# A two-layer conditioned block: the loads and warm-ups ahead of the first tile are reordered

**Trace summary.** One profiled execution on the slowest core, in us unless ns is written; L12 is line 12 of the kernel. 1 busy time (PEld: TensorE's weight loads), 2 busy tenths in 40 slices (PEclk: granted clock), 3 DMA queues, 4 the chain that ended last, 5 costly groups with the idle time before them and its releaser, 6 DMA issues.

```text
span 565.1 us, 6998 instructions
## 1 busy us (share of the span) xinstructions
PE 556.9 (99%) x2452; PEld 460.6 (82%) x2452; DVE 487.6 (86%) x744; ACT 210.8 (37%) x350; POOL 75.7 (13%) x100
## 2 busy tenths in 40 slices
PE   8999999999999999999999999999999999999995
PEld 8788888888888888888888888888888888888874
DVE  4899999898987988889897997969979698797966
ACT  4971643224523145241453116332162313631240
POOL 0000014100330004200052000510006100060002
PEclk9999999999999999999999999999999999999999
DMA  8743120422013300243002230031300311003301
GB/s 238 250 133 109 37 75 0 143 41 80 0 68 83 97 15 0 84 139 99 14 1 101 50 111 1 0 112 37 111 0 0 113 38 38 0 1 112 75 0 74
DMA packets 29950, 37.86 MB, mean 67 GB/s; under 512 B 3030, under 2 KB 19414, under 8 KB 29030
## 3 DMA queue, kind: packets, MB, share of 16 engines
q1 hardware_dynamic: 29490, 37.53, 22.2%
q10 hardware_dynamic: 436, 0.02, 0.1%
HBM read 20.73 MB, written 8.42 MB: 52 GB/s over the span
## 4 chain that ended last, share of the span: by engine, by line
PE 97%; DVE 1%; issue 0%; ACT 0%; POOL 0%; POOLq 0%; DVEq 0%
PE psA L311 14%; PE psA L312 14%; PE psA L313 14%; PE psB L311 12%; PE psB L312 12%; PE psB L313 12%; PE psA L471 5%; PE psA L472 5%; PE psA L475 5%; PE psA L522 1%; DVE res L838 1%; PE psB L331 0%; PE psB L330 0%; PE psB L334 0%; DVE normed L838 0%
## 5 line engine op out<-in xcount | busy, mean ns | idle before, releaser
L805 POOL TENSOR_TENSOR res<-res,beta_b 128x512 f32<-128x512 f32 x28 | 51.3, 1861 | 392.1 <-DVE xs_sgs L841 392.1
L972 DVE TENSOR_TENSOR_SCAN tr<-decay,tr_last,tr 128x512 f32<-128x512 f32 x64 | 78.5, 1268 | 0.0
L627 ACT ACTIVATE cts<-tr 128x512 fp32r<-128x512 f32 x32 | 20.3, 634 | 95.0 <-DVE tr L979 94.8
L841 DVE TENSOR_TENSOR cts<-tr,cts 128x512 fp32r<-128x512 f32 x64 | 50.7, 793 | 5.8 <-ACT cts L627 5.8
L918 DVE TENSOR_TENSOR_SCAN tr<-decay,ctx_last,y 128x512 f32<-128x512 f32 x32 | 53.4, 1710 | 0.0
L471 PE MATMUL psA<-wout,xs_sgs 128*128 128x512 f32 x128 | 50.0, 391 | 0.2 <-ACT xs_sgs L699 0.2
L472 PE MATMUL psA<-wout,xs_sgs 128*128 128x512 f32 x128 | 49.8, 389 | 0.0
L650 ACT ACTIVATE th<-psA,half_b 128x512 f32<-128x512 f32 x24 | 16.6, 690 | 85.9 <-PE psA L313 85.9
L838 DVE SCALAR_TENSOR_TENSOR tr<-th,blend,mod 128x512 f32<-128x512 f32 x64 | 45.3, 749 | 1.1
L312 PE MATMUL psB<-xs_sgs,wl 128*128 128x512 f32 x116 | 45.1, 389 | 0.0
L311 PE MATMUL psB<-xs_sgs,wl 128*128 128x512 f32 x116 | 45.1, 389 | 0.0
(11 more groups left out here) (177 smaller groups left out, 1233.7 us busy)
## 6 DMA issues: line engine op xcount, KB each, us to landing
res<-normed SPq DMA_DIRECT2D x64, 128.0 KB, 2.7
out<-res SPq DMA_DIRECT2D x32, 256.0 KB, 2.0
xraw<-in_x_t SPq DMA_DIRECT2D x7, 1024.0 KB, 4.9
mod<-mod_rows SPq DMA_DIRECT2D x8, 512.0 KB, 3.7
xraw<-in_x_t SPq DMA_DIRECT2D x4, 256.0 KB, 5.4
res<-in_w_subj SPq DMA_DIRECT2D x4, 256.0 KB, 5.5
res<-in_w_g SPq DMA_DIRECT2D x4, 256.0 KB, 3.9
res<-in_w_temp SPq DMA_DIRECT2D x4, 256.0 KB, 3.5
```

What stands on the lines that cost most here:

```text
L627: act.activation(cts[:, tr_slot(c), HI], tr0[:, c % 2], ACT.Copy).then_inc(bl_hi, 1)
L805: pool.tensor_tensor(res[:, j], res[:, j], beta_b[:], ALU.add).then_inc(res_beta, 1)
L841: return dve.tensor_tensor(dst, a, bits(hi), ALU.subtract)
L972: dve.tensor_tensor_scan(buf, decay[:, 1 + d:2 + d].to_broadcast([P, N]), buf, tr_last[:, d, c:c + 1], ALU.mult, ALU.add).then_inc(trace, 1)
```

**Old kernel.**

| | before |
|---|---|
| median of 3 runs | 567.11 us (566.86 to 567.17) |
| the profiled execution, its time | 567.14 us |
| its span in the trace | 565.1 us |
| TensorE busy | 556.9 us (99%) |
| VectorE busy | 487.6 us (86%) |
| ScalarE busy | 210.8 us (37%) |
| DMA traffic in the first 20 us | 4.74 MB, mean 237 GB/s |

**Computes.**

```python
W = weight[subject_id]; b = bias[subject_id]
x = x + einsum('bnh,boh->bno', x, W) + b           # L0
ctx = causal_ema(x, tau_ctx)                       # L1 from here
wg = sigmoid(concat([x, ctx]) @ Wg.T + bg);  gated = x * wg
h1 = gelu(x @ Wn1.T + bn1);  mod = 0.5 + sigmoid(h1 @ Wn2.T + bn2)      # D = 2 columns
traces = [causal_ema(gated * mod[d], tau_raws[d]) for d in range(2)]
temporal = sum_d(traces[d] * softmax(blend, axis=0)[d])
out = (gelu(x @ Wsoma.T + bsoma) * sigmoid(temporal @ Wtemp.T + btemp)) @ Wout.T
x = x + layernorm(out) * gamma + beta
```

**Modification.** The first two x quarters go out on ScalarE's queue at once. SyncE's queue sends the first two weight slices, then x quarter and slice in turn for 2 and 3, and then the four small tables that ScalarE's queue had. ScalarE makes the first slice's high half in two parts: columns 128 to 511 as soon as the slice has landed, columns 0 to 127 once the identity is added; TensorE takes the column blocks in the order 1, 2, 3, 0. VectorE makes the first x quarter's low half before it waits for the first slice. There are 10 warm-ups instead of 14.

```diff
-WARM_UPS = 14
+WARM_UPS = 10
@@ SyncE
-            def load_x0(c):
-                sp.dma_start(xraw[:, c], x_t[0, :, c]).then_inc(x0_in[c], 16)
-
-            load_x0(0)
             sp.wait_ge(ids_in, 16)
...
-            for k in range(KT):
+            load_weight(0)
+            load_weight(1)
+            for k in range(2, KT):
+                sp.dma_start(xraw[:, k], x_t[0, :, k]).then_inc(x0_in[k], 16)
                 load_weight(k)
-                if k + 1 < KT:
-                    load_x0(k + 1)
+            sp.dma_start(vec[:], vecs).then_inc(small_in, 16)
+            sp.dma_start(sca[:], scal.partition_broadcast(P)).then_inc(small_in, 16)
+            sp.dma_start(w2raw[:], w_n2).then_inc(small_in, 16)
+            sp.dma_start(bn2[:], bn_2).then_inc(small_in, 16)
             load_weight(AT_N1)
@@ TensorE, first_subject_layer
                 for k in range(KT - 1):
-                    pe.wait_ge(w_hi, AT_L0 + k + 1)
                     pe.wait_ge(xl, k + 1)
-                    for o in range(KT):
+                    if k == 0:
+                        pe.wait_ge(w0_part, 1)
+                    for o in (1, 2, 3, 0):
+                        if o == (1 if k else 0):
+                            pe.wait_ge(w_hi, AT_L0 + k + 1)
@@ ScalarE
-            act.dma_start(vec[:], vecs).then_inc(small_in, 16)
-            act.dma_start(sca[:], scal.partition_broadcast(P)).then_inc(small_in, 16)
-            act.dma_start(w2raw[:], w_n2).then_inc(small_in, 16)
-            act.dma_start(bn2[:], bn_2).then_inc(small_in, 16)
+            for k in range(2):
+                act.dma_start(xraw[:, k], x_t[0, :, k]).then_inc(x0_in[k], 16)
...
             high_x0(0)
+            act.wait_ge(stage_in[0], 16)
+            act.activation(wl0[:, 0, HI, P:], stage[0][:, P:], ACT.Copy).then_inc(w0_part, 1)
             for k in range(KT):
-                split_weight(k)
+                if k == 0:
+                    act.wait_ge(diag_done, 1)
+                    act.activation(wl0[:, 0, HI, 0:P], stage[0][:, 0:P], ACT.Copy).then_inc(w_hi, 1)
+                else:
+                    split_weight(k)
@@ VectorE
             for k in range(KT):
+                if k == 0:
+                    x_low(0, (k,))
                 dve.wait_ge(stage_in[k], 16)
                 add_identity(stage[k], k)
-                x_low(0, (k,))
+                if k > 0:
+                    x_low(0, (k,))
                 split_weight(k)
                 if k == 1:
                     small_constants()
```

More of the change, by code:

```diff
@@ L139, in build @@
         diag_done = sem("diag_done")
+        w0_part = sem("w0_part")
         w_hi, w_lo = sem("w_hi"), sem("w_lo")
```

**Predicted.** TensorE was taken to bound the kernel, 99% busy. Tables landing at 11.9 plus a 5.2 us chain start the last slice at 17.1 instead of 15.9: +1.2 us, the early 0.9 used up, so 568.3 us, range 566.8 to 569.6.

**After the run.** New time over old: 1.0024, so close to no change.

The changed kernel takes 568.54 us (median, 568.06 to 570.16) against 567.39 us (566.86 to 567.89) for the kernel before: 1.15 us more, a ratio of 1.0024 with a 95% interval of 1.0017 to 1.0031. The profiled execution took 568.28 us with a span of 566.1 us (before: 567.14 and 565.1).

The account below looks back on a forecast made before the run.

Parts of the forecast that it names:

- The path it named: Late small tables hold VectorE's constants, then ScalarE's exponentials, table load and last weight's halves delay the last slice: +1.2 us.
- its sum: Start of the last slice's matmuls: tables at 11.9 plus 5.2 gives 17.1 instead of 15.9, +1.2 us.
- The gain at the start: TensorE's first real matmul, after fewer warm-ups and an earlier high half, near 6.7 instead of 7.53, some 0.9 us earlier.
- The tables' landing: Small tables on SyncE's queue behind 1.5 MB of x and weights would land at about 11.9 us.
- one slice less ahead of the tables: In the landing estimate, 0.7 us at 370 GB/s taken off w_n1's landing at 13.2.
- an earlier start: In the landing estimate, the x quarters starting earlier, 0.5 us taken off w_n1's landing at 13.2.
- From the first constant to the last slice: Chain through VectorE and ScalarE from the tables' presence to the last slice's matmuls, 5.2 us.
- The waits were called too short: TensorE's waits of about 1 us should be too short to lower its clock, which is 1.00 throughout.
- The strongest way to the other side: Tables land by 9.5 us, VectorE never waits, the whole 0.9 us gain stays: 566.2 us.

**Why the prediction was right.**

The prediction was 568.3 us in 566.8 to 569.6, and 568.54 was measured. The path it named is the one that set the time. Two terms inside its sum were off and cancelled each other. Its chance of 0.50 for a kernel slower by over 0.2% was a near thing: the ratio is 1.0024, with an interval from 1.0017.

- The main cause. VectorE builds its constants behind the second weight slice and needs four small tables for that. The change puts these tables behind all weights and two x quarters on SyncE's queue. VectorE waited 2.76 us for the last one and began at 11.96 us, where it had begun at 10.66 before. With the tables alone moved, the kernel before took 568.96 us instead of 567.50, the loss by itself. With the tables alone sent early, the changed kernel took 566.26 us instead of 568.54, and the kernel before took 567.43 beside it: without the late tables the change gains.
- The gain at the start was forecast as 0.9 us, the first matmul near 6.7. It came at 6.66 instead of 7.53, 0.87 us earlier. The size was right, but it isn't shown that the warm-ups and the earlier halves alone brought it: with only the tables moved, and all 14 warm-ups kept, the first matmul came at 6.69 too, and in the changed kernel with 14 warm-ups at 7.09. Each of these is one trace.
- The tables' landing was forecast at 11.9 us. The hidden layer's first weight had landed at 13.2 before; 0.7 us were taken off for one slice less ahead of the tables, and 0.5 us for an earlier start (which makes 12.0). VectorE went on at 11.96. Here luck helped: that weight itself landed near 12.1, 1.1 us earlier than before and not 0.5, and the last table, at 11.87, was only 0.2 to 0.3 us ahead of it and not 0.7.
- From the first constant to the last slice 5.2 us were forecast, as before. It was 16.91 - 11.96 = 4.95, since in the kernel before the last low half was done at 15.67, 0.2 us before TensorE came to it at 15.88. The last slice so started 1.03 us later, where 1.2 was forecast.
- What was missing in the sum, though it didn't harm it: the last slice is not where the delay is fixed. ScalarE and VectorE split four more weight slices right behind it and then the first layer's output, and TensorE waits for them at the hidden layer. Its first matmul starts 8.2 us after the first constant before and 8.1 after (18.89 - 10.66, 20.07 - 11.96), so it comes 1.18 us later, and that is the loss of 1.15 us. The same 8.1 us hold with the tables alone moved (12.35 to 20.47) and with 14 warm-ups (11.71 to 19.83). Four kernels, with hidden layers at 18.89, 19.83, 20.07 and 20.47, took 567.4, 568.42, 568.54 and 568.96 us: each adds its delay to the end. The 8.1 us hold only while the tables are late. With the tables sent early it was 8.5 us (9.20 to 17.68), and TensorE, which had no wait left, set the start itself.
- That this chain counts also showed where the prediction had no word for it. With the constants and the exponentials moved behind all four slices, TensorE did all slices without a wait, and the kernel still took 567.43 us, no less than before, where 566.4 had been expected. ScalarE's wait for the constants and its table load of 1.28 us then held up the hidden layer's weight, and the hidden layer started at 19.05. The Trainium skill, "ScalarE: Activation LUTs", section "What ACT_TABLE_LOAD costs", gives about 1283 ns for the load, and the trace agrees with 1.28 us; it adds some 1380 ns of draining, of which this chain shows nothing, since the next instruction starts at 14.98 in that run, 0.01 us behind the load's end.
- The waits were called too short to lower TensorE's clock. In the changed kernel's profile they are 0.49, 1.18 and 0.42 us, and the granted clock is 1.00 in each stretch of the first 20 us. That is right for this kernel's profile, but close to wrong: see the last section.
- The strongest way to the other side was that the tables land by 9.5 us and the time is 566.2. The run with the tables sent early is that case: constants at 9.20 without a wait, 566.26 us. Its price was right.
- Fewer warm-ups are not the cause: with 14 of them the changed kernel took 568.42 us.
- The later sending of the hidden layer's first weight and the ones behind it isn't either: that weight landed near 12.1 us instead of 13.2 although it was sent later. With the queues as changed and the constants late the loss was mostly gone, and with the tables alone moved the new idle time stood ahead of slices 2 and 3.

**What to carry to other kernels.**

A small transfer at the end of a queue can land late for its size, so it belongs where its first reader needs it: here an 8-byte table, queued behind 1.5 MB of which a part was still under way, took 4.5 us and turned a gain of about 1.1 us into a loss of as much. When loads are reordered, follow every one of them to its first reader, and from there through the in-order work of the engines behind it; the price is read at the next place where the bounding engine waits. A queue that waits for something anyway is a cheap place for such tables: with two of them sent while SyncE waited for the ids, the first weight slice was issued at 3.04 us instead of 2.92. And a sum that comes out right doesn't prove its terms: read each of them in the trace after.

**What the runs showed of the hardware.**

With ten warm-ups and all tables on ScalarE's queue, TensorE stood idle for 2.18 us, from 5.65 to 7.83, after 4.1 us of warm-ups. Its granted clock was still 1.00 up to 8 us, then averaged 0.59 and 0.56 in the next two stretches of 2 us, and was 1.00 again from 12. At 0.50, the lower level of 1.2 GHz, a matmul of 512 columns took a turn of 0.43 us instead of 0.23, and the execution took 568.95 us where seven others of that kernel took 566.4 to 567.2. Gaps of 1.34 us and less in the other profiles left the clock at 1.00.

With 14 warm-ups instead, and all else equal, no execution of that kernel was above 567.22. The other kernels point the same way: of those with ten warm-ups, four of eleven executions (constants late), two of eleven (tables early) and one of twelve (the changed kernel, 570.16 us) lay 0.9 us or more above their median, and of those with 14 none did. The fallen clock can't be called the reason for all of them. The mean granted clock over the whole execution is 0.995 in the one that was profiled (568.95 us), 0.993 in the one at 569.51 and 0.994 in the one at 570.16. But in the other three long ones with all tables on ScalarE's queue it is 0.998, no lower than in the seven short ones, and 0.998 too in the two with the tables early. No trace of these was taken, so what made them longer is open.

The same warm-ups also didn't always take the same time: 28 pieces took 6.30, 4.94, 5.80 and 5.44 us in four kernels, and 20 pieces 4.64, 4.11, 4.48 and 4.34. In the shorter cases the last pieces follow each other faster than the first; the rows show a granted clock of 1.00 at either pace, so they don't say why. A number of warm-ups is thus not a fixed stretch of time, and 0.5 us of the idle 2.18 came from it (the ten warm-ups ended at 5.65 there and at 6.17 in the changed kernel).

Issuing a transfer costs its engine time too: each table took 0.45 to 0.54 us on ScalarE's sequencer. With four of them its first table load started at 3.66 instead of 1.65 us, and it took up x at 4.96 instead of 4.01.
